# Own quarter at the end of the token order instead of picked by a one-hot vector

### Which function is being tuned?

```python
x = x + _L0_attn_ref(_layernorm(x))   # rmsnorm, causal convolution of 4 taps, selective state space (256 channels, 16 states)
x = x + _L0_ffn_ref(_layernorm(x))    # mixture of 8 experts, the best one
x = x + _L1_attn_ref(_layernorm(x))   # 16 heads of 8, causal softmax, and a second linear attention over its errors
x = x + _L1_ffn_ref(_layernorm(x))    # mixture of 8 experts, the best two

# first block, the part that the change touches
conv = conv_b + sum((xp[:, k:k + L, :] * conv_w[:, k] for k in range(K)))   # xp: 3 zeros ahead of the sequence
x = jax.nn.silu(conv)
# third block
scores = jnp.where(causal, scores, -jnp.inf)
y_ar = jnp.einsum('bhqk,bhkd->bhqd', jax.nn.softmax(scores, axis=-1), v)
e = v[:, :, 1:, :] - y_ar[:, :, :-1, :]
qa = -jax.nn.leaky_relu(-q2 * scale, negative_slope=0.02)
ka = jax.nn.sigmoid(k2 * scale * 0.02)
ma = jnp.where(jnp.tril(jnp.ones((t - 1, t - 1), dtype=bool)), jnp.einsum('bhqd,bhkd->bhqk', qa, ka), 0.0)
y_ma = jnp.einsum('bhqk,bhkd->bhqd', ma, e)
```

### What was edited?

The host hands each core its tokens so that the own quarter is always the last 256 of 1024, with zeros in front where the core has fewer than 1024 tokens to know (cores of the first three quarters). The own rows become slices: xT, the transposed keys, y, e and x are read in place, and the one-hot products and sums go, as do a projection, a sigmoid and a transpose of own keys. In exchange, the filler tokens have to be kept out. The convolution bias is added by a product of one row (bias times a row of ones and zeros) on TensorE ahead of the four taps. Row 50 of each head's stacks becomes a mask row: one in the q stack, the lowest value at filler keys in the k stack; it is written by 8 DMAs from a single row and, for the first four heads, by a bias and an added tile in the copies out of PSUM. Tiles of filler keys are multiplied by zero in the keys of the state. The first own tile of keys is a slice of that product, so one semaphore step stands where two did.

```diff
+    nc.gpsimd.tensor_tensor(c["mask_rows"][:, :], *(c["ident"][:, at:at + 1] for at in MASK_ROWS), ALU.add).then_inc(s_const, 1)
...
+    bias_row = sb("bias_row", [1, E_SSM])
+    real = sb("real", [1, TOK])
     s_w_turned, s_w_out = sem("turned_weights"), sem("output_weights")
-    first_loads = 16 * 3
-    on_channel = 16 * (4 + len(per_core))
+    first_loads = 16 * 5
+    on_channel = 16 * (3 + len(per_core))
...
-        for name in ("conv_b", "wd2_b", "A_log", "W_D"):
+        for name in ("wd2_b", "A_log", "W_D"):
...
+        sp.wait_ge(edges[0][2], 3 * INITIAL_PIECES)
+        for tile, src, _, landed in edges:
...
             sp.dma_start(tile, src).then_inc(landed, 16)
+        act.dma_start(bias_row[:, :], ins["conv_b"].rearrange("(a e) -> a e", a=1)).then_inc(s_w_in, 16)
+        act.dma_start(real[:, :], real_row.rearrange("(a t) -> a t", a=1)).then_inc(s_w_in, 16)
...
-            nc.scalar.activation(xs[:, 0, e, :], free_bank[e], ACT.Silu, bias=w["conv_b"][:, e:e + 1]).then_inc(s_xs, 1)
+            nc.scalar.activation(xs[:, 0, e, :], free_bank[e], ACT.Silu).then_inc(s_xs, 1)
...
+        def bias_of_channel(n, e):
+
+            pe.wait_ge(s_w_in, first_loads)
+            nc.tensor.matmul(free_bank[e], bias_row[:, e * P:(e + 1) * P], real[:, n * CH:(n + 1) * CH], start=True, stop=False)
+
         def convolution(n, e, taps):
 
+            if taps[0] == 0:
+                bias_of_channel(n, e)
             for k in taps:
-                i = nc.tensor.matmul(free_bank[e], inT[:, e, k, :], xnT[:, n * CH + k:n * CH + k + CH], start=k == 0, stop=k == K_CONV - 1)
+                i = nc.tensor.matmul(free_bank[e], inT[:, e, k, :], xnT[:, n * CH + k:n * CH + k + CH], start=False, stop=k == K_CONV - 1)
...
+TWO_LOWEST = 0xF149F149
...
+MASK_ROWS = (STACK_ROWS, HEAD_AT + STACK_ROWS)
...
-    xT_own = sb("xT_own", [P, OWN])
+    xT_own = xT[:, TOK - OWN:]
...
-    k_first = sb("ka_first_own", [P, D])
-    kaT_own = sb("kaT_own", [P, OWN])
+    k_first = k_before[:, NT - OT, :]
+    kaT_own = kaT[:, TOK - OWN:]
...
-        for i in range(2):
-            step.mark(ops.tensor_tensor(picked[:, i, :, :].rearrange("p r (t c) -> p r t c", t=OT),
-                                        y_e[:, i, :, cols].rearrange("p (r t) c -> p r t c", t=OT),
-                                        own[:, :].unsqueeze(2).unsqueeze(3).broadcast_to([P, L // OWN, OT, GC]), ALU.mult))
-        eng.wait_ge(step.sem, step.n)
-        step(ops.tensor_tensor(picked[:, :, 0:2, :], picked[:, :, 0:2, :], picked[:, :, 2:4, :], ALU.add))
-        step(ops.tensor_tensor(own_ye[:, g, :, :, :].rearrange("p i t c -> p i (t c)"), picked[:, :, 0, :], picked[:, :, 1, :], ALU.add))
         for t in range(OT):
             i = ops.tensor_copy(e_spread[:, g, t, :, :].rearrange("p j (h d) -> p (j h) d", d=HD)[:, 0::GH + 1, :],
-                                own_ye[:, g, 1, t, :].rearrange("p (j d) -> p j d", d=HD))
+                                y_e[:, 1, NT - OT + t, cols].rearrange("p (j d) -> p j d", d=HD))
...
-        pool.wait_ge(s_xT_sb, NCH)
-        of_own = x_picked[:, :, :, :].rearrange("p r t d -> p r (t d)")
-        step(nc.gpsimd.tensor_tensor(of_own, xT[:, :].rearrange("p (r t) -> p r t", t=OWN),
-                                     own[:, :].unsqueeze(2).broadcast_to([P, L // OWN, OWN]), ALU.mult))
-        step(nc.gpsimd.tensor_tensor(of_own[:, 0:2, :], of_own[:, 0:2, :], of_own[:, 2:4, :], ALU.add))
-        nc.gpsimd.tensor_tensor(xT_own[:, :], of_own[:, 0, :], of_own[:, 1, :], ALU.add).then_inc(s_xT_own, 1)
+        pool.wait_ge(s_xn, NCH)
...
         def choose_x():
 
-            step(nc.gpsimd.tensor_tensor(x_picked[:, :, :, :], x_sb[:, :, :].rearrange("p (r t) d -> p r t d", t=OT),
-                                         own[:, :].unsqueeze(2).unsqueeze(3).broadcast_to([P, L // OWN, OT, D]), ALU.mult))
-            step(nc.gpsimd.tensor_tensor(x_picked[:, 0:2, :, :], x_picked[:, 0:2, :, :], x_picked[:, 2:4, :, :], ALU.add))
-            step(nc.gpsimd.tensor_tensor(x_picked[:, 0, :, :], x_picked[:, 0, :, :], x_picked[:, 1, :, :], ALU.add))
             pool.wait_ge(s_bias2, 2)
-            nc.gpsimd.tensor_tensor(x_own[:, :, :], x_picked[:, 0, :, :], w["b_proj"][:, :].unsqueeze(1).broadcast_to([P, OT, D]),
+            nc.gpsimd.tensor_tensor(x_own[:, :, :], x_own[:, :, :], w["b_proj"][:, :].unsqueeze(1).broadcast_to([P, OT, D]),
                                     ALU.add).then_inc(s_x_own, 1)
...
-                nc.scalar.activation(qst[rows, 0, 2 * pp + jp, n * CH:(n + 1) * CH], bank[SELECT_BANKS[i]][rows, :], ACT.Copy).then_inc(s_rows_sb[0], 1)
+                nc.scalar.activation(qst[rows, 0, 2 * pp + jp, n * CH:(n + 1) * CH], bank[SELECT_BANKS[i]][rows, :], ACT.Identity,
+                                     bias=c["mask_rows"][rows, 0:1]).then_inc(s_rows_sb[0], 1)
...
-        act.wait_ge(s_proj_own, 1)
-        nc.scalar.activation(kaT_own[:, :], bank[5][:, 0:OWN], ACT.Sigmoid, bias=w["b_k2"][:, 0:1], scale=SCALE * KEY_SCALE).then_inc(s_ka, 1)
...
+        dve.wait_ge(s_edges, EDGES)
...
-            nc.vector.tensor_scalar(kst[:, 0, pp, n * CH:(n + 1) * CH], bank[SELECT_BANKS[i]], c["ones_row"][:, 0:1], None, ALU.add).then_inc(s_rows_sb[1], 1)
+            nc.vector.scalar_tensor_tensor(kst[:, 0, pp, n * CH:(n + 1) * CH], bank[SELECT_BANKS[i]], c["ones_row"][:, 0:1],
+                                           filler[:, n * CH:(n + 1) * CH], ALU.add, ALU.add).then_inc(s_rows_sb[1], 1)
...
-        nc.vector.tensor_copy(k_first[:, :], bank[4][:, 0:P]).then_inc(s_kb, 1)
         nc.vector.tensor_tensor(k_before[:, :, :], ps[:, 6:8, :].rearrange("p b (t d) -> p (b t) d", d=D),
-                                before[:, :].unsqueeze(2).broadcast_to([P, NT, D]), ALU.mult).then_inc(s_kb, 1)
+                                valid[:, :].unsqueeze(2).broadcast_to([P, NT, D]), ALU.mult).then_inc(s_kb, 1)
...
-        pe.wait_ge(s_xT_own, 1)
-        nc.tensor.matmul(bank[4][:, 0:OWN], wT[:, 0, :], xT_own[:, :], start=True, stop=True)
-        nc.tensor.matmul(bank[5][:, 0:OWN], wT[:, 2, :], xT_own[:, :], start=True, stop=True).then_inc(s_proj_own, 1)
+        nc.tensor.matmul(bank[4][:, 0:OWN], wT[:, 0, :], xT_own, start=True, stop=True).then_inc(s_proj_own, 1)
         maximum(2)
         pe.wait_ge(s_qa, 1)
         select_rows(4)
-        pe.wait_ge(s_ka, 2)
+        pe.wait_ge(s_ka, 1)
...
-        nc.tensor.transpose(bank[4][:, 0:P], kaT_own[:, 0:P], ident[:, :])
...
-            nc.tensor.matmul(state_psum[:, g, 1, :], k_first[:, :], own_ye[:, g, 1, 0, :], start=True, stop=True).then_inc(s_st, 1)
+            nc.tensor.matmul(state_psum[:, g, 1, :], k_first, y_e[:, 1, NT - OT, rows], start=True, stop=True).then_inc(s_st, 1)
...
-                    nc.tensor.matmul(rows[g][:, i * P:(i + 1) * P], own_ye[:, g, 0, i, :], ident[:, :], start=i == 0, stop=False, skip_group_check=True)
+                    nc.tensor.matmul(rows[g][:, i * P:(i + 1) * P], y_e[:, 0, NT - OT + i, group_cols(g)], ident[:, :], start=i == 0, stop=False, skip_group_check=True)
...
-        x_own, own = sb("x_own", [P, OT, D]), sb("own", [P, L // OWN])
+        x_own = x_sb[:, NT - OT:, :]
...
-        initial = [(stack[...].rearrange("p s j t -> p (s j t)").bitcast(F32), value, s_stacks) for stack, value in zip(stacks, (0.0, TWO_ONES))]
+        initial = [(filler[:, :].bitcast(F32), 0.0, s_stacks)] + [(stack[...].rearrange("p s j t -> p (s j t)").bitcast(F32), value, s_stacks) for stack, value in zip(stacks, (0.0, TWO_ONES))]
+        masks = ins["filler_keys"].rearrange("(a t) -> a t", a=1)
+        ones = stacks[1][0:1, :, :, :].rearrange("p g h t -> p (g h t)")
+        from_second = lambda stack, rows: stack[rows, 1:, :, :].rearrange("p g h t -> p (g h) t")
+        edges = []
+        for at in MASK_ROWS:
+            edges.append((filler[at:at + 1, :].bitcast(F32), masks, s_stacks, s_edges))
+            edges += [(stacks[0][at:at + 1, g:to, :, :].rearrange("p g h t -> p (g h t)"), ones[:, 0:(to - g) * GH * L], s_stacks, s_edges)
+                      for g, to in ((1, 3), (3, 4))]
+        edges += [(from_second(stacks[1], slice(at, at + 1)).bitcast(F32),
+                   masks.unsqueeze(1).broadcast_to([1, (GROUPS - 1) * PAIRS, L // 2]), s_stacks, s_edges) for at in MASK_ROWS]
...
-        each.append({**shared, "in_L0_attn_resid": np.ascontiguousarray(inputs["L0_attn_resid"][batch:batch + 1]),
-                     "in_own_quarter": np.eye(quarters, dtype=np.float32)[quarter],
-                     "in_before_own": (np.arange(NT) < quarter * OT).astype(np.float32)})
+        first = L - (quarter + 1) * OWN
+        tokens = np.zeros((1, L, D), dtype=np.float32)
+        tokens[0, first:] = inputs["L0_attn_resid"][batch, :(quarter + 1) * OWN]
+        real = (np.arange(L) >= first).astype(np.float32)
+        each.append({**shared, "in_L0_attn_resid": tokens, "in_real_tokens": real, "in_valid_tiles": real[::P].copy(),
```

(44 more changed lines are left out.)

### Where does the old version spend its time?

One profiled execution on the slowest core, in us unless ns is written; L12 is line 12 of the kernel. 1 busy time (PEld: TensorE's weight loads), 2 busy tenths in 40 slices (PEclk: granted clock), 3 DMA queues, 4 the chain that ended last, 5 costly groups with the idle time before them and its releaser, 6 DMA issues. The chain is left out here.

```text
span 449.9 us, 7486 instructions; the slowest of 8 cores (443.9 to 449.9 us)
## 1 busy us (share of the span) xinstructions
PE 385.1 (86%) x1822; PEld 188.0 (42%) x1822; DVE 287.0 (64%) x458; ACT 231.0 (51%) x411; POOL 174.4 (39%) x262
## 2 busy tenths in 40 slices
PE   2999977678978848999588997999999999997497
PEld 2434323233433325577344433344344343365376
DVE  2389989999999941246577569665767774002124
ACT  4365773654545313552372563667666748641270
POOL 2607775698996610023354442020343221230000
PEclk9988888887888875899587888888888888897679
DMA  4600000000000000000033365000000000000000
GB/s 103 123 1 1 0 1 0 1 2 1 0 1 1 0 0 1 1 0 3 9 121 103 105 164 170 5 1 1 1 1 1 2 1 1 1 1 1 0 1 14
DMA packets 15464, 10.67 MB, mean 24 GB/s; under 512 B 6633, under 2 KB 12385, under 8 KB 15424
## 3 DMA queue, kind: packets, MB, share of 16 engines
q1 hardware_dynamic: 14736, 10.06, 8.7%
q10 hardware_dynamic: 688, 0.14, 0.1%
HBM read 7.08 MB, written 2.59 MB: 21 GB/s over the span
## 5 line engine op out<-in xcount | busy, mean ns | idle before, releaser
L1537 DVE TENSOR_REDUCE att_top<-ps 128x2 f32<-128x1024 f32 (+2 forms) x72 | 86.7, 1223 | 31.4 <-PE ps L1663 19.9
L1469 ACT ACTIVATE att_pT<-ps 128x512 f32<-128x512 f32 (+2 forms) x160 | 80.4, 555 | 39.7 <-PE ps L1731 38.8
L266 POOL TENSOR_TENSOR ssm_h<-ssm_h,ssm_c_rows 128x512 f32<-128x512 f32 x64 | 80.5, 1269 | 14.2 <-DVE ssm_h L478 9.6
L601 PE MATMUL ps<-ssm_h,ident 128*128 128x512 f32 x128 | 73.3, 708 | 0.0
L1731 PE MATMUL ps<-q_stack,k_stack 128*128 128x512 bf16 (+3 forms) x192 | 53.5, 366 | 2.5 <-ACT att_pT L1469 1.8
L1663 PE MATMUL ps<-k_stack,q_stack 128*128 128x512 bf16 (+2 forms) x224 | 50.2, 344 | 2.5 <-DVE att_top L1537 1.3
L1385 POOL TENSOR_SCALAR_AFFINE_SELECT att_pT<-att_pT 128x512 f32<-128x512 f32 x32 | 20.2, 634 | 78.4 <-ACT att_pT L1469 78.3
L334 ACT ACTIVATE ps<-ssm_dt,ssm_neg_a 128x512 f32<-128x512 f32 x64 | 43.2, 688 | 8.2 <-DVE ssm_h L478 8.0
L1746 PE MATMUL ps<-att_pT,att_v_group 128*32 128x512 f32 (+3 forms) x384 | 46.5, 565 | 0.3 <-POOL att_pT L1385 0.3
L340 ACT ACTIVATE ssm_c_rows<-ps 128x512 f32<-128x512 f32 x32 | 19.1, 596 | 46.2 <-PE ps L582 42.7
L478 DVE TENSOR_TENSOR_SCAN ssm_h<-ps,ssm_carry,ssm_dbx 128x512 f32<-128x512 f32 x32 | 39.3, 1270 | 2.8 <-DVE ssm_dbx L464 2.8
(11 more groups left out here) (265 smaller groups left out, 485.0 us busy)
## 6 DMA issues: line engine op xcount, KB each, us to landing
stack_rows<-parts_then_experts SPq DMA_DIRECT2D x12, 192.0 KB
q_stack<-stack_rows SPq DMA_DIRECT2D x6, 200.0 KB
k_stack<-stack_rows SPq DMA_DIRECT2D x6, 200.0 KB
parts_then_experts<-in_L_ffn_W SPq DMA_DIRECT2D x2, 512.0 KB
parts_then_experts<-in_L_ffn_w SPq DMA_DIRECT2D x1, 1024.0 KB
x_sb<-in_L_attn_resid SPq DMA_DIRECT2D x2, 256.0 KB, 4.6
att_v_next<-att_xl SPq DMA_DIRECT2D x1, 508.0 KB
ssm_w_in_w<-in_L_attn_in_w ACTq DMA_DIRECT2D x1, 128.0 KB, 3.8
```

What stands on the lines that cost most here:

```text
L266: nc.gpsimd.tensor_tensor(v, v, c_rows[:, g % BUFS, :], ALU.mult).then_inc(s_hc, 1)
L601: nc.tensor.matmul(y_bank[e], ident[:, :], h[:, g % BUFS, e, :], start=g == SECOND, stop=g % N_STATE == N_STATE - 1).then_inc(s_red, 1)
L1469: nc.scalar.activation(to, keys_by_pair(k), ACT.Exp, scale=SCALE).then_inc(s_p, 1)
L1537: nc.vector.tensor_reduce(to, scores, AX.X, ALU.max).then_inc(s_max, 1)
```

### How long did it take before?

| | |
|---|---|
| time, median of 3 runs | 451.5 us (451.1 to 452.32) |
| profiled execution, slowest core (core 5) | span 449.9 us, granted TensorE clock 0.816 |
| same, fastest core (core 2) | span 443.9 us, clock 0.835 |
| same, medians of the dies | 445.2 us at 0.831 (die 0), 447.2 us at 0.823 (die 1) |
| PE busy | 385.1 us (86%) |
| DVE busy | 287.0 us (64%) |
| ACT busy | 231.0 us (51%) |
| POOL busy | 174.4 us (39%) |

### Did it help?

Slower: a run takes 0.58% more time than it did.

The changed kernel takes 454.84 us (median of 7 runs, 453.32 to 455.84) against 451.5 us before: ratio 1.0058, 95% interval 1.0039 to 1.0077, which is 2.6 us on 451.5 us. It is slower. In some executions the cores of one die or both show a lower clock and the time is some per cent longer; all ratios and mean spans here leave those out, so 1.0058 is not 454.84 over 451.5.

The account below looks back on a forecast made before the run. TensorE was taken to bound the kernel, busy 385.1 of 449.9 us. The terms 1.9 + 0.3 + 0.5 - 1.2 gave plus 1.5 us, 453.0 us, range 448.5 to 455.5.

Parts of the forecast that it names:

- the bias products of the first half: Start's chain before the first scan: ten products of 512 columns where eight had been, plus 1.9 us.
- those of the second half: Two bias products of the second half, running beside VectorE's first scan steps: plus 0.3 us.
- the first linear product waits for the whole masked product of the keys: Attention's linear products: they wait for the 1.21 us masked product, plus 0.8 us, less VectorE slack, so 0.5 us.
- what is taken away: Picking x, xT and earlier groups on GpSimd, own key projection and transpose on TensorE: minus 1.2 us for all.
- removing the picking: Attention's end: spread copies end at 412.86, TensorE needs them only at 413.60 without idling, so removal saves nothing.
- The other side: Clock, six cores on partly zero data: slowest core granted 0.01 more, 3 us go, 450.0 us; chance of faster 0.26.

### Why the time rose, and what of the prediction held

The main cause is the bias product: the convolution bias, which ScalarE used to add while it copied out of PSUM, is now a float32 product of one row by 512 columns on TensorE ahead of the four convolution products (taps) of each half of the tokens and each group of 128 channels. This was shown on two chips on which the kernel before takes 431.7 and 432.0 us. Kernel against kernel on the same chip, by the mean of the eight core spans: the product put alone into the kernel before adds 2.4 us; the whole change adds 1.9 us; the change with the bias left on ScalarE (bias also on the filler tokens) takes away 1.7 us. So inside the change the product costs 3.6 us (1.9 + 1.7, standard error 0.4) and hides a gain. The times of the slowest core say the same: 0.5% slower with the product alone, 0.46% faster without it. Why it costs 3.6 us inside the change and 2.4 us (error 0.3) alone is open.

About 2.1 of the 3.6 us is the products' own time in the chain of convolution, silu, rank and step sizes: the first scan starts at 34.4 us (median of the cores whose taps were fast) instead of 32.3 us. The other 1.5 us (error 0.3) goes with the product having one row: with the same number of products and columns but 128 rows the mean span fell from 429.6 to 428.1 us (the bias then also reaches the filler tokens, and a product takes 0.86 us instead of 1.05 us). What is seen to differ is the TensorE clock. With the one-row product ahead of the taps, 9 of 40 cores ran the first taps at the lower clock level (6.36 us instead of 3.70 us) and 13 others fell to it between 32 and 36 us (granted 0.57 to 0.63); with 128 rows none of eight did. By how late such cores reach the attention's keys this is worth about 1 us on the mean core, an estimate (they start the masked product of the keys 2.9 and 1.2 us later than cores with neither). That the low clock is the whole of the 1.5 us is not shown. With the one-row product moved behind the taps no core had either slow stretch, and the mean span was still 429.4 us (error 0.4), against 429.6 us with it ahead. Why the number of rows goes with the clock is not known.

- That the time rises from 451.5 to 453.0 us, range 448.5 to 455.5, slower the likeliest: the time is 454.84 us, in the range, and slower; the rise by the ratio is 2.6 us instead of 1.5 us. That the sum came so near is in part luck. On the two other chips the rise of 1.9 us is made of 2.1 us of own time, 1.5 us that goes with the single row and a gain of 1.7 us; the forecast had 1.9, 0.3 and 1.2 us there, and 0.5 us for a wait that can't be found in the time. What it left out and what it counted too much nearly cancel.
- That the bias products of the first half add 1.9 us ahead of the first scan: held in size, 2.1 us where the clock is at its higher level. It missed that on some cores (none to four of eight in a profile) the first scan starts at 37.2 to 38.6 us, 3 to 4 us later still.
- That those of the second half cost 0.3 us: this term was too small. The third product is where the clock fell on other cores; the four taps behind it took 5.40 us, and 3.60 us in the kernel with 128 rows. Both slips are one: I had taken a product's cost as its columns, and left out the clock of the products behind it.
- That the first linear product waits for the whole masked product of the keys, 0.5 us: the wait is there (TensorE idles 1.07 us instead of 0.19 us; the forecast read the 0.19 us as the time behind the copy of the first own keys, which is 0.25 us), but with it moved away the kernel did not get faster (430.8 us against 429.9 us of the changed program with full data on the same chip), and the attention up to the last value product took 144.9 us against 145.1 us. The 0.5 us can't be found in the time.
- That what is taken away is worth 1.2 us: in direction right, 1.7 us (0.25 us error). One step of it failed. That removing the picking (the one-hot products and sums) at the attention's end saves nothing, since TensorE reaches the product that needs it later without idling, holds only at a low clock, where the twelve state products took 2.74 us. With more clock they took 1.69 us, and TensorE did wait for the picking. From the kernel before and the changed kernel, core 1 each, on one chip:

```profile
388.35 1.69 PE L1770 MATMUL ps<-att_y_and_e,att_ka_before 128*128 128x32 f32 x12 [1.72 <-DVE att_y_and_e L1249]
...
390.30 0.61 PE L1772 MATMUL ps<-att_own_y_and_e,att_ka_first_own 128*128 128x32 f32 x2 [0.26 <-DVE att_e_spread L1259]
...
391.69 3.62 PE L1787 MATMUL ps<-att_ma,att_e_spread 128*32 128x128 f32 x16
```

```profile
390.27 1.50 PE L1766 MATMUL ps<-att_y_and_e,att_ka_before 128*128 128x32 f32 x12 [1.72 <-DVE att_y_and_e L1264]
...
391.60 0.41 PE L1768 MATMUL ps<-att_y_and_e,att_ka_before 128*128 128x32 f32 x2
...
392.79 3.12 PE L1783 MATMUL ps<-att_ma,att_e_spread 128*32 128x128 f32 x16
```

  From the first state product to the first spread product it is 3.34 us before (granted clock 0.67) and 2.52 us after (0.81). Not all of this is the clock: at 0.78 to 0.79 it is 3.34 us with the picking and 2.6 us without it, and at 0.50 it is 3.95 us with and without. Over eight cores, from the last value product to the output projection, the mean went from 11.9 to 11.1 us. From the start of the masked product of the keys to the end it went from 186.1 to 185.0 us, so about 0.9 of the 1.1 us gained there lies at the attention's end. These are one execution each, and the second was granted more clock there; the rest of the 1.7 us I can't put to a place.
- The other side, that partly zero data raise the clock by 0.01 and the time ends at 450.0 us: did not come. In the two profiles the slowest core was granted 0.870 instead of 0.816, and its span still grew by 2.0 us. Between 90 and 150 us, where much of that clock came, VectorE is busy for 57.4 of 60 us in both, so more clock for TensorE buys little there. The changed program on full data for all cores is as slow (0.53%) as with zero rows.

The size on the first chip, 2.6 us, was not taken apart there; the split above is from chips that grant more clock. Whether the first chip's rise of the clock in the state space block has to do with the change was not tried.

The Trainium skill, page "TensorE: Matmul & The Clock Gate", section "Part 1: The HAM clock gate", says that TensorE runs at half rate by default and that activity releases it. The traces agree: the same passes of 512 columns came 0.86 us and 0.43 us apart, the 1.2 and the 2.4 GHz level. On the cores with a slow start the low level held through the one-row product and most of the taps behind it; with a product of 128 rows in its place it was gone before the first tap on all eight cores.

### What carries over to other kernels?

A bias that ScalarE adds in an activation that it does anyway cost 0.09 us here (a silu of 128x512 took 0.69 us with it and 0.60 us without). Moved to a product of one row it costs the product's full columns on TensorE's chain, 1.05 us. In these runs the one-row product ahead of the taps also went with slow clock stretches on about half of the cores; the same product with 128 rows, or behind the taps, did not, and only the one with 128 rows had a shorter mean span. When a chain on TensorE is short of slack, look at the distance between the starts of its passes on every core, not on the slowest alone. Whether work "hides" beside a TensorE stretch depends on the clock of that stretch: cost it at both levels that the trace shows.

### What did the runs show of the hardware?

- A float32 product of one row by 512 columns took 1.05 us, one of 128 rows 0.86 us behind others at the same clock (start to start, 18.02 to 18.88 us).
- The granted clock of the first stretch is no witness: it shows 1.00 from 14 to 20 us on a core whose taps ran at half rate there.

```profile
core 0: us, PE busy (x) PEld busy (x) DVE busy (x) ACT busy (x) POOL busy (x), PEclk, DMA share, GB/s
14.00:20.00 6.00, 6.00 (x8) 2.19 (x7) 1.20 (x4) 0.19 (x1) 5.02 (x19) 1.00 0.63 140
```

- The kernel before took 451.5 us on one chip and 431.7 and 432.0 us on two others; clock 0.816 to 0.835 on the first, 0.934 to 0.946 on the last.
- In the first profile after, cores 0, 1, 4 and 5 were granted 1.00 from 300 to 350 us while cores 2, 3, 6 and 7 stayed at 0.81. The same page of the Trainium skill tells of a limit at 13/16 (0.81) that takes the whole die once three of its cores run dense products. The level agrees, the whole die doesn't: within each die two cores were at 0.81 and two at 1.00. The measurement decides.
